# First batch of a small attention: order of VectorE's bias multiplies and of GpSimd's low parts of the output weights

### Which function is being tuned?

```python
q = (hidden_states @ Wq).reshape(b, s, NUM_HEADS, HEAD_DIM)
kv = hidden_states @ Wkv
k, v = (kv[..., :HEAD_DIM], kv[..., HEAD_DIM:])
scores = jnp.einsum('bqhd,bkd->bhqk', q, k) * scale
bias = slopes[:, None, None] * (pos[None, None, :] - pos[None, :, None]).astype(jnp.float32)
scores = jnp.where(causal[None, None], scores + bias[None], -jnp.inf)
attn = jax.nn.softmax(scores, axis=-1)
out = jnp.einsum('bhqk,bkd->bqhd', attn, v).reshape(b, s, h)
return out @ Wo
# in the caller, first layer:
x = _layernorm(x + _L0_attn_ref(x, L0_attn_Wq, L0_attn_Wkv, L0_attn_Wo), axis=-1)
```

### Which lines change?

In batch 0, VectorE makes the 20 biases that remain in the loop in portions of 4, 2, 3, 3, 3, 3 and 2, behind chunks 0 to 6, where it made four behind each of chunks 0 to 4. In chunk 1 they come behind the queries' low parts instead of ahead of them. GpSimd makes the four low parts of the output weights behind its normalising of chunks 5 and 6, two each time, where it made one behind each of chunks 0 to 3. The calls for the first twelve biases have the new arguments and do the same work.

```diff
+            WO_LOW = {5: (0, 1), 6: (2, 3)}
+
             def wo_low(kc):
                 pool.wait_ge(w_hi, NW + kc + 1)
                 nc.gpsimd.tensor_tensor(wo2[1][:, kc, :], wo_raw[:, kc, :], wo2[0][:, kc, :].bitcast(F32),
...
                         normalised(NC0 * b + c, c)
-                    if not before and c < KC:
-                        wo_low(c)
+                    for kc in WO_LOW.get(c, ()) if not before else ():
+                        wo_low(kc)
...
-            def biases(c):
-                for j in range(QH):
-                    own.step(nc.vector.tensor_scalar_mul(bias[:, QH * c + j, :], distance[:],
-                                                         alibi_slopes(H0)[chunk_head(c, j)]))
+            BIASES = {0: (12, 16), 1: (16, 18), 2: (18, 21), 3: (21, 24), 4: (24, 27), 5: (27, 30), 6: (30, 32)}
+
+            def biases(first, last):
+                for i in range(first, last):
+                    own.step(nc.vector.tensor_scalar_mul(bias[:, i, :], distance[:],
+                                                         alibi_slopes(H0)[chunk_head(i // QH, i % QH)]))
...
-                    if not before and c + 3 < NC0:
-                        biases(c + 3)
                     if c == (0 if before else 1):
                         q_low(b, 1)
+                    if not before and c in BIASES:
+                        biases(*BIASES[c])
```

More of the change, by code:

```diff
@@ L677, in _ @@
             dve.wait_ge(const, CONSTS)
-            biases(0)
+            biases(0, 4)
             low(0, wk2[1][:], spread(wkv_raw[:, :, 0:DH0], 2, P // DH0), wk2[0][:])
@@ L683, in _ @@
                 low(2 + i, *(x[:, 2 * i:2 * i + 2, :] for x in (wq2[1], wq_raw, wq2[0])))
-            biases(1)
+            biases(4, 8)
             k_low(0)
-            biases(2)
+            biases(8, 12)
             q_low(0, 0)
```

### What did one profiled run look like?

The page is one execution under the profiler, slowest core; times in us unless marked ns, Lnnn a source line. Parts: engine busy times, 40 slices in busy tenths (PEclk is TensorE's granted clock), DMA queues, the critical chain, the costliest instruction groups (busy, mean ns, idle before and its releaser), DMA issues. The chain is left out here.

```text
span 897.0 us, 14102 instructions
## 1 busy us (share of the span) xinstructions
PE 848.7 (95%) x4856; PEld 700.5 (78%) x4856; DVE 680.3 (76%) x1378; ACT 450.4 (50%) x1114; POOL 386.1 (43%) x278
## 2 busy tenths in 40 slices
PE   7789999998999999999988999999999999999987
PEld 7477777766888888888877888888887777888765
DVE  6976767775854456554389899888899999999876
ACT  6789899987332345333364333333444333343414
POOL 1555455552200000000335656666574766676634
PEclk9899999999999999999999999999999999999999
DMA  8000000000223323332313333223223333232002
GB/s 298 25 24 1 26 0 0 1 1 25 87 91 104 105 93 118 123 114 83 117 44 118 118 118 118 102 88 115 95 71 118 117 118 118 88 116 85 7 1 94
DMA packets 20147, 73.64 MB, mean 82 GB/s; under 512 B 3840, under 2 KB 4352, under 8 KB 16128
## 3 DMA queue, kind: packets, MB, share of 16 engines
q1 hardware_dynamic: 20096, 72.99, 23.2%
HBM read 70.88 MB, written 2.10 MB: 81 GB/s over the span
## 5 line engine op out<-in xcount | busy, mean ns | idle before, releaser
L445 POOL TENSOR_TENSOR a_p<-a_p,a_rinv 128x512 f32<-128x512 f32 (+1 forms) x63 | 92.0, 1482 | 104.1 <-DVE a_rinv L635 104.1
L177 POOL TENSOR_TENSOR a_wq0l<-a_q_raw,a_wq0h 128x768 fp32r<-128x768 f32 x32 | 63.2, 1988 | 145.3 <-ACT a_wq0h L149 145.3
L497 ACT ACTIVATE a_p<-a_sc,a_nmax 128x256 f32<-128x256 f32 (+1 forms) x256 | 112.9, 451 | 4.7 <-DVE a_nmax L608 4.5
L1110 DVE SCALAR_TENSOR_TENSOR f_gated<-f_th,banks 128x512 f32<-128x512 f32 x28 | 19.2, 687 | 91.3 <-ACT f_th L1020 91.3
L177 POOL TENSOR_TENSOR a_wq1l<-a_q_raw,a_wq1h 128x768 fp32r<-128x768 f32 x32 | 63.0, 1984 | 58.2 <-ACT a_wq1h L149 58.2
L608 DVE CUSTOM_DVE_ANT_0 a_sc<-a_ps_s,a_bias 128x256 f32<-128x256 f32 (+1 forms) x256 | 74.4, 347 | 7.9 <-PE a_ps_s L761 7.3
L1020 ACT ACTIVATE f_th<-banks 128x512 f32<-128x512 f32 x28 | 16.7, 598 | 111.2 <-PE banks L283 111.2
L1582 DVE TENSOR_TENSOR early<-banks,early 128x1536 f32<-128x1536 f32 (+2 forms) x48 | 58.5, 1219 | 14.9 <-PE banks L283 13.3
L976 POOL TENSOR_TENSOR f_ln_rstd<-f_ln_ve,mhalf 128x2 f32<-128x2 f32 x4 | 2.8, 698 | 140.0 <-DVE f_ln_ve L215 140.0
L1589 DVE TENSOR_REDUCE a_sc<-early 128x12 f32<-128x1536 f32 (+2 forms) x48 | 58.1, 1211 | 0.6
L799 PE MATMUL a_ps_t<-ident,a_p 128*128 128x128 f32 x384 | 54.9, 279 | 2.5 <-ACT a_pt_k L519 2.1
(11 more groups left out here) (320 smaller groups left out, 2793.0 us busy)
## 6 DMA issues: line engine op xcount, KB each, us to landing
a_q_raw<-wqkv SPq DMA_DIRECT2D x15, 1536.0 KB, 6.2
a_p_raw<-wproj SPq DMA_DIRECT2D x16, 1024.0 KB, 4.8
gu_raw<-ffn SPq DMA_DIRECT2D x28, 512.0 KB, 3.9
early<-ffn SPq DMA_DIRECT2D x28, 256.0 KB, 2.6
x<-hidden SPq DMA_DIRECT2D x1, 2048.0 KB, 14.0
out<-x SPq DMA_DIRECT2D x8, 256.0 KB, 2.0
a_xs<-hidden SPq DMA_DIRECT2D x3, 512.0 KB, 3.3
a_q_raw<-wqkv SPq DMA_DIRECT2D x4, 384.0 KB, 3.5
```

Source lines behind the costliest of these rows:

```text
L177: self.nc.gpsimd.tensor_tensor(self.wq2[e][1][:, kc, :], self.q_raw[:, kc, :], self.wq2[e][0][:, kc, :].bitcast(F32), ALU.subtract).then_i ...
L445: nc.gpsimd.tensor_tensor(p[:, c % 2, :, :], p[:, c % 2, :, :], spread(rinv[:, c % 2, t, :], 2, p.shape[-1]), ALU.mult).then_inc(done, 1)
L497: last = nc.scalar.activation(p[:, c % 2, j, :], s[:, c % 2, j, :], ACT.Exp, scale=-1.0, bias=nmax[:, c % 2, j:j + 1], accum_out=rsum[:, c ...
```

### How fast was the old version?

| what | value |
|---|---|
| time, median of three runs | 896.86 us (895.81 to 900.59) |
| time of the profiled execution | 898.79 us |
| its span | 897.0 us |
| mean granted TensorE clock | 0.988 |
| PE busy | 848.7 us (95%) |
| DVE busy | 680.3 us (76%) |
| ACT busy | 450.4 us (50%) |
| POOL busy | 386.1 us (43%) |

### Did it help?

Faster: a run takes 0.6% less time than it did.

| what | before | after |
|---|---|---|
| time, median of 20 runs each | 897.75 us (895.81 to 901.02) | 893.08 us (889.44 to 895.72) |
| ratio, 95% interval | | 0.994, 0.9928 to 0.9952 |
| span of the profiled execution | 897.0 us | 891.6 us |
| VectorE's first to eighth reciprocal of batch 0 | 46.06 us | 40.37 us |

The kernel became faster by 0.6%: 4.7 us by the medians. One execution scatters by several microseconds, so the table has a second measure that does not: the time between two fixed instructions of the first batch, VectorE's first and eighth reciprocal (24.15 and 70.21 us before, 24.23 and 64.60 us after).

What follows compares the result with a forecast made beforehand. The prediction took ScalarE as the limit in the first batch's chunks, with only its idle time, 5.3 us, to be saved: 896.9 - 5.3 = 891.6 us, with a range of 889.4 to 894.8 us.

Steps and rivals of the forecast that it cites:

- Each bias gets through once per GpSimd instruction, so both halves attack one wait: First batch, chunks 1 to 5: four bias multiplies take 0.89 us with GpSimd idle, 3.60 and 3.73 us while it works.
- Chunk 1 would be 2.5 us shorter: Chunk 1: low parts go first, two biases end near 27.9 us, chunk 2 starts there instead of at 30.4.
- Chunks 2 to 4 would fall from 6.35 to about 4.9 us: VectorE, chunks 2 to 4: three biases end about 0.5 us behind GpSimd's two instructions, instead of 1.3 us later.
- VectorE alone would give 7 us, but ScalarE becomes the limit and leaves 5.3: First batch: VectorE would save about 7 us, but only ScalarE's idle time, together 5.3 us, can be saved.
- The moved low parts would fit where GpSimd idles: GpSimd's moved low parts, twice 2.6 us, fit its idle 5.2 and 3.8 us ahead of the next normalising.
- The strongest way to slower: held normalising, and a lower clock: Low parts hold normalising or batch 1's first output product, clock falls in two chunks: 8 us lost, about 899.6; chance 0.03 slower.
- The rest is a chain that starts earlier, 891.6 us: Rest of the program: a chain that starts 5.3 us earlier, 896.9 - 5.3 = 891.6 us.

### Why was the prediction right, and which of its steps missed?

**The cause.** The kernel became 0.6% faster (897.75 to 893.08 us, ratio 0.9928 to 0.9952) because VectorE's bias multiplies in chunks 1 to 4 of the first batch have fewer GpSimd instructions to stand behind, and in chunk 1 the queries' low parts no longer stand behind them. While GpSimd works, a plain multiply of a 128x256 tile gets through about once per GpSimd instruction instead of every 0.22 us. The change saves 5.69 us from VectorE's first to its eighth reciprocal of the first batch. Moving GpSimd's low parts alone saved 4.30 us there; the new order and portions of the biases alone saved 1.37 us. The proof of the mechanism is a run that moved nothing and only made each multiply also keep its largest value: the multiplies then started 0.34 us apart whatever GpSimd did, and 6.53 us were saved (891.61 us, ratio 0.9911 to 0.9961). What bounds the gain is ScalarE, which from chunk 1 to chunk 6 has 0.28 us of waiting left of about 5.3.

By the Trainium skill, page "SBUF — State Buffer", section "Who interferes with whom", a tensor_scalar can run in a two-port mode that contends with GpSimd for a port pair held for a whole instruction, and the form that also writes out its accumulator cannot; these runs agree, with 3.73 us for four plain multiplies and 1.4 us for four of the other form beside the same GpSimd work.

**Each bias gets through once per GpSimd instruction, so both halves attack one wait.** Right. With GpSimd's third instruction gone, four biases took 2.66 us in chunk 2 instead of 3.73. With the third instruction kept and only three biases, they still ended just behind it, 3.53 us after they began, and a chunk fell only from 6.36 to 6.16 us. So in chunks 2 to 4 the third instruction was worth about 1.1 us a chunk (6.36 to 5.28 us), and the smaller portion 0.2 us.

**Chunk 1 would be 2.5 us shorter.** It was 2.66 us shorter (7.70 to 5.04). The prediction did not say how much of it the order carries. The changed kernel with the biases put back ahead of the queries' low parts lost 1.59 us of the 5.69, of them 1.19 us in chunk 1, because two biases wait 2.13 us there and only 0.72 us behind the low parts. I had put the order at 0 to 0.6 us ahead of that run. TensorE's granted clock also fell to 0.55 from 30 to 33 us in it; how much of the loss is the clock's is not shown.

**Chunks 2 to 4 would fall from 6.35 to about 4.9 us.** They took 5.08 us each, so three chunks saved 3.8 us and not 4.4. They are no longer VectorE's alone to set, as the next step shows.

**VectorE alone would give 7 us, but ScalarE becomes the limit and leaves 5.3.** Right in its reason; its size was off by two amounts that partly cancel. From its exponentials of chunk 1 to those of chunk 6, ScalarE took 31.52 us and now takes 25.59, with 0.28 us of waiting left. Taking the loop's 20 biases away altogether shortened this only to 25.23 us, so the changed kernel is within 0.36 us of ScalarE's floor. The 5.3 us, the sum of ScalarE's waits, were too small for what came of them: 5.93 us. I added up its waits; its records in a row overlap by about 0.1 us, which each wait costs too and which probably makes up most of the rest. The prediction also left out that the biases moved behind chunks 5 and 6 cost something there: VectorE's chunk 5 takes 5.35 us and took 4.52, and ScalarE takes 10.38 us from chunk 6 to 7 and took 10.14. The sum that the runs show is 5.93 - 0.24 = 5.69 us. The same piece takes 9.93 us with only GpSimd's low parts moved, and 9.48 us both without the loop's biases and with the other form of multiply; none of these three has a slow bias behind chunks 5 and 6. None of the forecast's terms looked at that place; that its 5.3 came so close is in part luck.

**The moved low parts would fit where GpSimd idles.** Right: GpSimd still idled 2.59 and 1.29 us behind them.

**The strongest way to slower: held normalising, and a lower clock.** Neither came. The granted clock from 18.7 to 60 us rose from 0.92 to 1.00. Given back alone it was worth nothing: when extra matmuls kept chunk 2 at the full clock in the kernel before, where VectorE sets the chunks, the time from the first to the eighth reciprocal was 0.02 us longer and the kernel took 897.11 us (ratio 0.997 to 1.0014). In the changed kernel, with ScalarE at its limit, a fall may cost something; no run shows how much.

**The rest is a chain that starts earlier, 891.6 us.** Right through the first attention and the feed-forward, where the two traces stay 5.6 us apart. The predicted 891.6 us took 5.3 us off a median of three runs (896.9 us); over 20 runs each, the medians lie 4.7 us apart, at 897.75 and 893.08 us, and the ratio's interval allows 4.3 to 6.5 us. The forecast of 891.6 us lies 1.5 us below the measured median, 0.9 us of it because the kernel before was taken at 896.9 us and not 897.75. Behind the feed-forward the distance of the traces was mostly between 4.8 and 8.8 us. The kernel with the extra matmuls gained 1.7 us there on the kernel before, which its first batch cannot explain; what makes that part vary from run to run stays open.

### What carries over to other kernels?

When a short VectorE instruction takes far longer beside GpSimd than alone, and ends each time just behind one of GpSimd's, look at where GpSimd's work can go, and at the form of the instruction; splitting the work into smaller portions brought little here (0.2 us a chunk). In order of what they were worth here: a form that GpSimd does not hold up (6.5 us, with nothing moved), taking GpSimd's instruction out of that time (4.3 us), and work that is not held up put ahead of the one that is (1.6 us, with the clock's part in it). These do not add up, as ScalarE is the next limit: with no biases in the loop at all, 7.0 us were saved. Work that is spread over more steps must be paid in the new ones: here 0.8 us in VectorE's chunk 5. And when two engines both look busy throughout, ask each one's own instructions how far they moved: without the biases VectorE's fifth reciprocal came 1.8 us sooner, but ScalarE's exponentials of chunk 6 only 0.36 us.

### What did the runs show of the hardware?

- The faster form was the worse one. Four 128x256 float32 multiplies in their plain form take 0.89 us with GpSimd idle, 0.22 us each, and a single one lasts up to 1.36 us while GpSimd works; with the accumulator they start 0.34 us apart either way.
- GpSimd's own instructions hardly suffer: two normalising instructions took 2.94 us beside the plain multiplies and 2.89 us beside the other form.
- A fall of TensorE's granted clock can be free where another engine sets the pace. Between 30 and 36 us of the kernel before it was 0.50, after a wait of 3.1 us; with the wait filled with matmuls it was 1.00, a fall to 0.72 came between 42 and 48 us, and chunks 2 to 4 of VectorE stayed at 6.36 to 6.37 us throughout.
